# Two graph layers: the norms' small constant added by POOL ahead of its power, and another order for layer 0's first three weights

### What is the reference?

```python
# layer 0
q, k, v = heads(x @ Wq), heads(x @ Wk), heads(x @ Wv)          # 8 heads of 32
e = where(q @ k.T >= 0, q @ k.T, 0.2 * (q @ k.T))
h = softmax(where(adj > 0, e, NEG)) @ v
out = layernorm(h, g1, b1)                                     # norm a0
out = layernorm(concat([out, x]) @ Wffn.T, g2, b2) + x         # norm b0
# layer 1, on the result of layer 0
attn = softmax((x @ Wq + bq) @ (x @ Wk + bk).T / sqrt(32))
o = sum((attn * (adj == r)) @ (x @ Wv[r] + bv[r]) for r in range(4))
x = layernorm(x + o @ Wo + bo, g1, beta1)                      # norm a1
x = layernorm(x + gelu(x @ W1 + b1) @ W2 + b2, g2, beta2)      # norm b1

def layernorm(x, g, b):
    return (x - mean(x)) * rsqrt(var(x) + 1e-5) * g + b
```

### What was edited?

POOL fills a 128x2 tile with 1e-5 at the start. In each of the four norms DVE stops after the merging of the statistics; POOL waits for that, adds the constant, waits for its own addition, and takes the power. At the start, the three weight matrices of layer 0 are sent for in the order key, query, value and no longer value, key, query.

```diff
+        eps = sb("eps", [P, T])
...
-        early = [(wv0[:, :, :], chunks(w["L0_gnn_Wv"]), wv0_loaded), (wk0[:, :, :], chunks(w["L0_gnn_Wk"]), wk0_loaded),
-                 (wq0[:, :, :], chunks(w["L0_gnn_Wq"]), wq0_loaded)]
+        early = [(wk0[:, :, :], chunks(w["L0_gnn_Wk"]), wk0_loaded), (wq0[:, :, :], chunks(w["L0_gnn_Wq"]), wq0_loaded),
+                 (wv0[:, :, :], chunks(w["L0_gnn_Wv"]), wv0_loaded)]
...
+            nc.gpsimd.memset(eps[:, :], EPS).then_inc(eps_ready, 1)
...
+            pool.wait_ge(eps_ready, 1)
...
             def rstd(key, n):
 
-                _, _, var, rs = ln[key]
-                _, _, var_ready, rstd_ready = ln_sem[key]
+                _, mv, ve, rs = ln[key]
+                _, moments_done, var_ready, rstd_ready = ln_sem[key]
+                pool.wait_ge(moments_done, n + 1)
+                nc.gpsimd.tensor_tensor(ve[:, :], mv[:, :, 1], eps[:, :], ALU.add).then_inc(var_ready, 1)
                 pool.wait_ge(var_ready, n + 1)
-                nc.gpsimd.tensor_tensor(rs[:, :], var[:, :], minus_half[:, :], ALU.pow).then_inc(rstd_ready, 1)
+                nc.gpsimd.tensor_tensor(rs[:, :], ve[:, :], minus_half[:, :], ALU.pow).then_inc(rstd_ready, 1)
...
             def stats(key, n, tile):
 
-                st, mv, ve, _ = ln[key]
-                stats_done, moments_done, var_ready, _ = ln_sem[key]
+                st, mv, _, _ = ln[key]
+                stats_done, moments_done, _, _ = ln_sem[key]
...
                 last.then_inc(moments_done, 1)
-                dve.wait_ge(moments_done, n + 1)
-                nc.vector.tensor_scalar_add(ve[:, :], mv[:, :, 1], EPS).then_inc(var_ready, 1)
```

More of the change, by code:

```diff
@@ L203, in graph_layers_kernel @@
         ident_ready = sem("ident_ready")
-        half_ready = sem("half_ready")
+        half_ready, eps_ready = sem("half_ready"), sem("eps_ready")
         bqs_ready = sem("bqs_ready")
```

### What did one profiled run look like?

One profiled execution on the slowest core, in us unless ns is written; L12 is line 12 of the kernel. 1 busy time (PEld: TensorE's weight loads), 2 busy tenths in 40 slices (PEclk: granted clock), 3 DMA queues, 4 the chain that ended last, 5 costly groups with the idle time before them and its releaser, 6 DMA issues.

```text
span 3678.3 us, 90424 instructions
## 1 busy us (share of the span) xinstructions
PE 3566.1 (97%) x31744; PEld 2783.4 (76%) x31744; DVE 3169.1 (86%) x7300; ACT 2758.0 (75%) x7165; POOL 1270.4 (35%) x1098
## 2 busy tenths in 40 slices
PE   5899999999999999999999999999999999999997
PEld 4677777777778777777777777777777777777775
DVE  3888988888889889889889889889889888888884
ACT  4677777777777777777777777777777777777772
POOL 1233333333333333333333333333333333333332
PEclk7999999999999999999999999999999999999998
DMA  3000100010010001001001001001001000100000
GB/s 106 24 27 26 31 29 26 29 31 26 29 31 26 29 26 31 26 26 34 26 26 34 26 26 34 26 26 34 26 26 30 30 26 29 31 26 29 31 15 9
DMA packets 113439, 107.93 MB, mean 29 GB/s; under 512 B 9216, under 2 KB 113152, under 8 KB 113408
## 3 DMA queue, kind: packets, MB, share of 16 engines
q1 hardware_dynamic: 110736, 107.51, 9.5%
q10 hardware_dynamic: 2672, 0.01, 0.0%
HBM read 90.71 MB, written 16.78 MB: 29 GB/s over the span
## 4 chain that ended last, share of the span: by engine, by line
PE 91%; ACT 5%; DVE 2%; issue 1%; POOL 0%; DMA 0%; ACTq 0%; POOLq 0%; SPq 0%; DVEq 0%
PE G L732 25%; PE O L732 20%; PE SC L732 17%; PE T L732 11%; PE T L817 7%; PE S L732 6%; ACT SC L502 4%; PE S L738 2%; PE G L738 2%; PE T L738 1%; PE SC L915 1%; ACT oT L456 1%; DVE A L673 1%; ACT PT L449 0%; DMA wk_sb<-in_L_gnn_Wk 0%
## 5 line engine op out<-in xcount | busy, mean ns | idle before, releaser
L673 DVE TENSOR_TENSOR A<-PT,M 128x2048 f32<-128x2048 f32 x512 | 1142.6, 2282 | 3.3 <-PE O L732 3.3
L441 ACT ACTIVATE P<-P 128x256 f32<-128x256 f32 x1024 | 517.6, 514 | 61.7 <-DVE P L603 60.3
L595 DVE CUSTOM_DVE_ANT_0 P<-SC,negm 128x256 f32<-128x256 f32 x1024 | 374.3, 419 | 181.1 <-issue 181.1
L732 PE MATMUL O<-A,V 128*32 128x256 f32 x8192 | 497.1, 384 | 6.6 <-DVE V L646 6.6
L732 PE MATMUL G<-w_sb,gT 128*128 128x256 f32 x2048 | 471.1, 383 | 1.9 <-ACT gT L538 1.9
L502 ACT ACTIVATE SC<-SC,nb 128x256 f32<-128x256 f32 x1024 | 462.7, 455 | 4.7 <-DVE nb L651 4.7
L449 ACT COPY PT<-T 128x512 f32<-128x512 f32 x512 | 298.5, 583 | 194.1 <-PE T L817 194.0
L732 PEld LDWEIGHTS G<-w_sb,gT 128*128 128x128 f32 x2048 | 380.2, 191 | 69.7 <-issue 20.2
L732 PEld LDWEIGHTS O<-A,V 128*32 128x32 f32 x8192 | 248.8, 110 | 204.7 <-issue 60.4
L514 ACT ACTIVATE PT<-SC 128x512 f32<-128x512 f32 x512 | 271.8, 600 | 160.5 <-PE SC L732 102.6
L382 POOL TENSOR_SCALAR M<-adjT_in 128x512 bf16<-128x512 int32 x256 | 375.6, 1495 | 0.0
(11 more groups left out here) (129 smaller groups left out, 8281.8 us busy)
## 6 DMA issues: line engine op xcount, KB each, us to landing
xT<-in_xT SPq DMA_DIRECT2D x64, 256.0 KB, 2.8
adj_in<-in_adj SPq DMA_DIRECT2D x64, 256.0 KB, 3.0
xTf<-in_xT SPq DMA_DIRECT2D x64, 256.0 KB, 2.7
xb<-in_x SPq DMA_DIRECT2D x64, 256.0 KB, 2.7
adjT_in<-in_adjT SPq DMA_DIRECT2D x64, 256.0 KB, 2.8
out_x<-r SPq DMA_DIRECT2D x64, 256.0 KB, 2.2
A<-in_L_gnn_Wv SPq DMA_DIRECT2D x4, 256.0 KB, 6.0
gT<-in_L_gnn_W SPq DMA_DIRECT2D x1, 1024.0 KB, 8.3
```

Source lines behind the costliest of these rows:

```text
L441: last = nc.scalar.activation(pb[:, 0:N], pb[:, 0:N], ACT.Exp, bias=pb[:, N:N + 1], scale=-1.0, accum_out=sum0[:, t, u:u + 1])
L595: last = nc.vector.tensor_tensor_reduce(out=pb[:, 0:N], in0=two(SC[u % Q])[:, t, :], in1=negm[:, t, :], scale=-1.0, scalar=BIG, op0=ALU.ad ...
L673: nc.vector.tensor_tensor(A1[:, :, q, :, :], probs, M1[:, :, :, :], ALU.mult).then_inc(A1_ready, 1)
L732: return nc.tensor.matmul(out_, lhsT, rhs, start=start, stop=stop)
```

### How long did it take before?

| | |
|---|---|
| median of 3 runs | 3680.43 us |
| the profiled execution's own time, its span | 3680.23 us, 3678.3 us |
| busy over the span: PE, DVE, ACT, POOL | 97%, 86%, 75%, 35% |
| busy in the 1000 us from 1000 to 2000: PE, DVE, ACT, POOL | 991.13, 887.84, 776.23, 356.71 us |
| granted clock of TensorE in that stretch, in the first 100 us, over the run | 1.00, 0.76, 0.987 |
| POOL's power, 128x2, x256 in all | about 0.70 us each |
| POOL's elementwise multiplication on 128x2 (`begun`) x64 | 0.228 us each |
| first 256 KB weights, issue to landing: value, key, query | 4.5, 5.8, 6.3 us |
| their issues: value, key, query | 1.24, 1.74, 2.24 us |

### What happened to the run time?

About level: a run takes 0.23% more time than it did.

The changed kernel took 3688.1 us (median of 15 runs, 3683.09 to 3689.82), the kernel before beside it 3678.76 us (15 runs, 3674.8 to 3681.21). The ratio is 1.0023, with a 95% interval of 1.0016 to 1.003: slower by 9.3 us. The profiled execution took 3689.82 us, its span is 3688.3 us, 10.0 us over that of before.

A forecast was written before the change was run, and what follows sets the result against it. The prediction took PE, busy 991 of 1000 us, to set the loop's time. It summed 3680.4 - 1.7 + 0 to 3 to about 3679 us, 8 times in 10 between 3672 and 3687.

The forecast's parts named there:

- Nothing in the loop, or at most a tenth of a us a round: Steady loop: later norms just use up PE's slack, so the change costs 0 to 3 us in the sum.
- DVE's freed time is worth nothing: Loop: about 97 us taken from DVE, 1.5 us a round, is off PE's path and becomes DVE idle time.
- the later norm just fits into PE's slack: Norm a0: DVE ends some 0.4 us later, x2l near 1720.64, PE's load at 1720.75; slack just used up.
- The strongest rival: Loop: late norm holds PE's F1.0 by 0.2 us in 64 rounds, 13 us, 3692 us; slower by over 0.2%: 0.10.
- the first weights bring 1.7 us: Start: key weights, sent for first, land some 1.7 us sooner; the start and PE's first stages move by that.

### Why was the prediction wrong?

**The main cause.** The change puts an 8-byte tile, in which it keeps the constant, ahead of all tiles of activations and so moves these by 32 bytes. PE's float32r products then come slightly further apart, and a round (the work of one graph in the steady loop) takes 55.72 us and not 55.62, some 6 us in 60 rounds. The kernel before with such a tile, unused, and nothing else took 3684.0 against 3678.3 us (ratio 1.002, 1.0011 to 1.0029) with the round at 55.72 us; the whole change with its tile allocated last took 3677.8 us (ratio 0.9997, 0.9988 to 1.0006) with the round at 55.63 us. This is 5.7 of the 9.3 us; why shifted tiles slow these products isn't known.

**"Nothing in the loop, or at most a tenth of a us a round", 0 to 3 us in the sum: this step failed.** It counted instructions and waits and took PE's own work for a constant. (A tenth of a us in each of 64 rounds would have been 6.4 us, not 3, and a tenth is what came, by another way than the late norm.) The loop lost 6.05 us between the profiled executions, all in the pace of products that wait for nobody: the 96 float32r products of a round took 15.15 us where they had taken 15.05, and the other products 40.58 us both times, at a granted clock of 1.00. The allocation stood in the diff and was not read as a part of the change. The other terms missed too: the time up to the first store of the output was to shrink by 1.7 us and grew by 2.05 in the profiled execution, and the time behind the last of the 60 rounds, which had no term, grew by 1.90. The kernel with the unused tile alone, at 3684.0 us, is still inside the range of 3672 to 3687 us: what takes the changed kernel out of it is the rest of the 9.3 us, whose cause is open.

**That DVE's freed time is worth nothing: right.** DVE's busy time fell by 80.2 us, and with the addition moved alone, its tile allocated last, the time was 3679.4 against 3678.3 us. In the steady rounds PE waits for nothing that DVE makes.

**That the later norm just fits into PE's slack: right, with its size too large.** DVE was expected to end norm a0, the first norm of layer 0, some 0.4 us later; it was 0.22 us. The addition took 0.19 us on POOL in that round and the wait behind it some 0.08, and POOL's work on x2b, ahead of both, ended only 0.1 us later than before. PE's load for the product that needs the norm's result moved by 0.01 us.

**The strongest rival, that the late norm holds PE in each round: it didn't happen in the loop.** With the norm as late as in the changed kernel (DVE waits 47.5 us for it in all, where it waited 15.1) and all tiles at their old addresses, the round was 55.63 us. In the fill (the rounds before the first store of the output), where PE does wait for DVE, it happened once. There PE waited 1.93 us and not 1.68 for x2l, the operand that DVE makes right behind the norm (timelines of PE, of before, then of after):

```profile
163.52 0.39 PE L732 MATMUL G<-x2h,w1h_sb 128*128 128x256 f32 x1 [1.68 <-DVE x2l L708]
...
166.77 1.03 PE L732 MATMUL S<-wf,oT 128*128 128x256 f32 x4
```

```profile
163.81 0.39 PE L735 MATMUL G<-x2h,w1h_sb 128*128 128x256 f32 x1 [1.93 <-DVE x2l L711]
...
168.73 1.03 PE L735 MATMUL S<-wf,oT 128*128 128x256 f32 x4
```

The product behind the wait starts 0.29 us later, and the products between these lines take another 1.67 us. The next two fences tell why, with the stretch from 165.0 to 168.6 us of the kernels before and after (busy time of each engine, then the granted clock, PEclk, 1.00 and 0.53):

```profile
165.00:168.60 3.60, 3.60 (x19) 3.18 (x18) 3.60 (x3) 2.46 (x4) 0.00 (x0) 1.00 0.00 0
```

```profile
165.00:168.60 3.60, 3.60 (x13) 2.98 (x12) 3.60 (x3) 0.84 (x2) 0.00 (x0) 0.53 0.00 0
```

PE was granted 0.53 of its clock right behind the longer wait, so nearly all of the stretch at 1.2 GHz, where it had 2.4 GHz before. The longer wait alone doesn't bring this about. In the kernel with the change in full and its tile last PE waited as long at the same place and kept its clock (its timeline of PE, then the 3.6 us that lie as far behind the wait):

```profile
159.75 0.38 PE L735 MATMUL G<-x2h,w1h_sb 128*128 128x256 f32 x1 [1.91 <-DVE x2l L711]
```

```profile
160.94:164.54 3.60, 3.60 (x21) 3.21 (x20) 3.60 (x3) 2.16 (x4) 0.00 (x0) 1.00 0.00 0
```

By the Trainium skill ("TensorE: Matmul & The Clock Gate", "What's actually happening"), the gate judges by how busy PE has lately been and its window runs freely, so that the same work can fall on either side; the trace agrees in so far as waits of 1.93 and 1.91 us were followed by either level. In the kernel with the change in full and its tile last the first store came at 205.2 us, against 208.9 before and 211.0 after, so these 2 us of the fill are no fixed price of the late norm.

**That the first weights bring 1.7 us: the step held, the yield did not last in the changed kernel.** PE's first product began at 5.88 us and not at 7.70. But the eight products of layer 0's queries then took 3.75 us where they had taken 1.97, and the scores behind them began at 14.83 us against 14.86. That isn't the order's doing: with the new order and the tile last the same eight took 1.97 us and the scores began at 13.02 us, with the new order alone 1.96 us and 12.93 us, and with the old order and the unused tile they took 3.75 us. The order alone measured 3676.1 against 3678.3 us (ratio 0.9995, 0.9986 to 1.0004): nothing that can be told from noise.

**What stays open.** The unused tile makes 5.7 us of the 9.3. Fill and drain of single executions differ by more than the rest: behind the last of the 60 rounds' stores the kernel before had 132.2 us left, the changed one 134.1 and that with the unused tile 128.1. The intervals of the two ratios, 1.0023 for the change and 1.002 for the tile, overlap nearly wholly, so whether the other 3.6 us belong to the change isn't shown. The granted clock points to fill and drain: its mean over a run was 0.9871 in the 15 runs of the changed kernel, 0.9885 in the 11 with the unused tile, 0.9893 in the 11 of the whole change with its tile last, and 0.9883 in 33 of the kernel before. By an estimate from these means the changed kernel spent some 10 us more at 1.2 GHz than the one with the tile alone, which can cost up to 5 us. Why its clock was down for longer isn't shown; the changed kernel was not timed beside the others.

### What carries over to other kernels?

A new tile is a change of its own: it moves all that is allocated behind it, and where PE is busy 99% of a round, a change of 0.2% in its pace (0.10 of 55.62 us here) is a whole result. Allocate new tiles last, or time the old kernel with the tile alone, before a small difference is put down to the instructions. And an addition taken from an engine that PE doesn't wait for in the loop brings nothing, while the engine that gets it must be asked when it is free.

### What did the runs show of the hardware?

Where tiles lie in SBUF can change the pace of PE at a granted clock of 1.00. Shifting the tiles of activations by 32 bytes while the weights stayed took a round from 55.62 to 55.72 us; shifting them by 64 bytes gave 55.69 us, and a mixed shift, of 0 for the tiles ahead of `xh1` and of 32, 64, 96 and 128 bytes for those behind, gave 55.63 us. With the shift of 32 bytes only the float32r products changed their pace, by 1.0 ns each on the mean. All of the starts are multiples of 32 bytes, and all kernels had the same products. The Trainium skill ("SBUF — State Buffer", "Operand start alignment") asks of a start only that it be a multiple of the element's size, and says that its rule is about legality, not speed; the runs agree with the rule, and they show that speed can differ between legal places.

The 48 float32r products of 256 columns, each with a weight load of its own, came every 119.4 ns on the mean in the kernels that kept their addresses; without the first, 0.20 us long, it was 117.7 ns. By the Trainium skill ("TensorE: Matmul & The Clock Gate", "Wait — 56ns, not 53.3ns?"), products back to back come every N / 2.4 GHz and some 2.5 ns more, 109.2 ns by an estimate for these; the trace is 8 to 10 ns above that in the kernel before, so such products have something else on top, and what moved with the addresses is a little over 1 ns of it.
